# Pairwise max and min with one operand from PSUM, new filler on TensorE, single steps for q's copies, and a new order of all steps

## The chip, the cores and the metric

The kernel runs on the 8 cores of one Trainium2 chip. Every core computes 4 of the 32 sequences, and no core talks to another. The metric is device time in microseconds of the slowest core. Engines are named as in the profile: PE is TensorE, DVE is VectorE, ACT is ScalarE, POOL is GpSimd, SP is SyncE.

## The reference

One decoder layer over x of shape (32, 128, 128). A gated linear-recurrence mixer, a cross attention that keeps only the 32 largest scores of each query, and a quantised feed-forward part follow one another, each with a residual and a layer norm.

```python
x = layernorm(x + mixer(x))            # rmsnorm, conv of 4, silu, in_proj, chunked scan, head_mix, gate, out_proj, + residual
x = layernorm(x + xattn(x, ctx))
x = layernorm(x + ffn(x))              # 128 -> 512 -> 128, values and weights rounded and clipped

def xattn(queries, ctx):               # 16 heads of 8 channels, 128 keys
    scores = einsum('bhqe,bhke->bhqk', Q, K) / sqrt(8)
    top_vals, top_idx = top_k(scores, 32)          # max(16, 128 // 4)
    scores = full(-inf).at[..., top_idx].set(top_vals)
    return einsum('bhqk,bhke->bhqe', softmax(scores), V) @ Wo + bo
```

## The kernel before

**Units.** A core has 4 sequences of 16 heads. Two heads of one sequence are a *unit*, so there are 32 units, u = 0 to 31; sequence 0 has units 0 to 7, sequence 1 has 8 to 15, and so on. For unit u, PE multiplies q and masked k into the PSUM bank `ps_scores` (step `scores`, L1724), ACT copies the 128x256 scores to one of 8 slots of `sc_sb` in SBUF (`scores_copy`, L1327), and DVE finds the 32 largest of each row in four rounds of 8 (`top_round`, L848: MAX8 finds eight, MATCH_REPLACE8 strikes them out, for both heads). The step `top.n` is round n % 4 of unit n // 4.

**Highs and lows.** For units 1 to 30 the search is made shorter: `halves` (L900) takes, for two units at once (a *batch*, named by its first unit), the larger and the smaller of each pair of scores 64 apart, and writes them to `split`. Rounds 0 and 1 look at the 64 highs alone, rounds 2 and 3 at all 128. Both inputs come from `sc_sb`.

**After the search.** POOL subtracts the 32nd largest and the largest score (`gaps`, L786, and `falls`, L796). PE turns the gaps, ACT takes sign and square (`signs`), PE counts ranks (`rank`), ACT makes the barred mask (`barred`), PE adds it to the turned falls (`weigh`, `bar_rest`), ACT exponentiates (`exps`), PE multiplies with v (`times_v`). ACT also does the mixer's and the outputs' activations and copies, `q_copy` among them: it brings q to `qT` in four activations, one for each group of 32 rows. PE's `scores(u)` waits for the quadrant of q it reads.

**Order.** Nothing is scheduled at run time. One list, `ORDER`, names every step of all engines; each engine runs through it and issues its own steps, so only the order among one engine's own steps counts. Semaphores tie the engines together. An instruction that waits holds up everything behind it on its engine. The mixer of sequence 0 comes first, those of sequence 1 (group 1) and of sequences 2 and 3 (group 2) run between units.

**Bank use.** `scores(u)` writes the first 256 columns of `ps_scores` and waits only until the copy of unit u-1 is done, so up to 7 units can be copied ahead of DVE. `warm` and `idle` steps are matmuls whose results nobody reads; the tuples `WARM` and `IDLE` hold their counts: 69 and 56 in all. Of the 69, 33 come after L1520's wait at the very end.

Of the kernel before, what the change touches and what calls it, by code (L numbers as in the profile page):

```python
# [95 lines left out]
def head_masks():  # L96
# [14 lines left out]
    warm.0 setup_idents.0 squares.0 x_turn.0 setup.0 warm.1 rms.0 xs.0 xs_turn.0 warm.2 ctx_turn.0 warm.3 xn.0  # L111
    conv.0 setup_keys.0 wqc.0 warm.4 setup_marks.0 conv_exp.0 ctxT_copy.0 conv_cap.0 xT_copy.0 project_kv.0
    conv_sigmoid.0 warm.5 k_copy_low.0 silu.0 project_dt.0 project_values.0 dt_exp.0 bias.0 wqc_copy.0 dt_cap.0
    rope.0 softplus.0 kw.0 bias_copy.0 cum.0 rope_sum.0 mixer_residual.0 kw_copy.0 cap_cum.0 project_gate.0 vin.0
    decay.0 squares.1 warm.6 gate_exp.0 chunk_cum.0 decays.0 chunk_decay.0 gate_cap.0 ctx_turn.1 mk.0 state.0
    chunk_exps.0 setup_mix.0 rms.1 warm.7 seed.0 carry_cum.0 mk_copy.0 xs.1 carry.0 gate_sigmoid.0 raw_start.0
    setup_wo.0 squares.2 mix.0 xs_turn.1 warm.8 gated.0 rms.2 project_out.0 first_raw.0 xn.1 mixer_sum.0
    k_copy_high.0 warm.9 clip_xn.1 conv.1 mixer_rstd.0 ctxT_copy.1 first_scores.0 mixer_offset.0 xs.2 project_v.0
    x1.0 top.0 conv_exp.1 x1_turn.0 xs_turn.2 falls.0 x1T_copy.0 top.1 v_attn_copy.0 conv_cap.1 project_q.0 xn.2
    q_copy.0 clip_xn.2 top.2 scores.1 conv.2 top.3 scores_copy.1 gaps.0 conv_sigmoid.1 highs.1 lows.1 scores.2 top.4  # L120
    silu.1 conv_exp.2 falls.1 top.5 project_dt.1 project_values.1 scores_copy.2 top.6 dt_exp.1 scores.3 v_copy.1
    dt_cap.1 project_kv.1 softplus.1 top.7 rope.1 scores_copy.3 cum.1 k_copy_low.1 scores.4 highs.2 project_gate.1
    lows.2 turn_gaps.0 scores_copy.4 cap_cum.1 top.8 signs.0 decay.1 top.9 vin.1 gate_exp.1 decays.1 conv_cap.2
    mixer_residual.1 top.12 k_copy_high.1 scores.5 gate_cap.1 weigh.0 top.10 gaps.1 scores_copy.5 conv_sigmoid.2
    scores.6 chunk_cum.1 highs.4 idle.0 chunk_decay.1 idle.1 state.1 scores_copy.6 rank.0 chunk_exps.1 top.16
    gate_sigmoid.1 seed.1 silu.2 barred.0 lows.4 v_attn_copy.1 carry_cum.1 top.13 turn_gaps.1 carry.1 scores.7
    signs.1 idle.2 top.14 ctx_turn.2 bar_rest.0 mix.1 scores_copy.7 rank.1 falls.2 top.11 project_dt.2 exps.0
    barred.1 idle.3 top.15 gaps.2 weigh.1 mx_copy.1 top.20 dt_exp.2 bar_rest.1 gaps.3 turn_gaps.2 highs.6 exps.1
    gated.1 signs.2 top.17 project_out.1 top.24 rank.2 ctxT_copy.2 times_v.0 mixer_sum.1 barred.2 top.28
    mixer_mean.1 weigh.2 mixer_spread.1 dt_cap.2 top.18 bar_rest.2 turn_gaps.3 mixer_rstd.1 project_kv.2 signs.3  # L130
    mixer_offset.1 top.29 falls.3 x1.1 top.21 quantise_w1.0 exps.2 x1_turn.1 rank.3 top.19 weigh.3 x1T_copy.1
    softplus.2 top.22 project_q.1 barred.3 times_v.1 q_copy.1 times_v.2 lows.6 gaps.4 cum.2 scores.8 falls.4
    turn_gaps.4 top.25 scores_copy.8 residual.0 signs.4 top.23 scores.9 cap_cum.2 idle.4 top.26 bar_rest.3 decay.2
    rank.4 scores_copy.9 project_values.2 k_copy_low.2 gaps.5 top.30 scores.10 exps.3 highs.8 barred.4
    scores_copy.10 chunk_cum.2 turn_gaps.5 v_attn_copy.2 idle.5 chunk_decay.2 lows.8 v_copy.2 weigh.4 top.32 falls.5
    scores.11 signs.5 bar_rest.4 top.27 rank.5 exps.4 top.31 gaps.6 scores_copy.11 top.36 barred.5 scores.12 rope.2
    k_copy_high.2 turn_gaps.6 highs.10 weigh.5 lows.10 bar_rest.5 scores_copy.12 top.40 project_vT.0 signs.6
    project_gate.2 top.44 scores.13 chunk_exps.2 decays.2 rank.6 times_v.3 top.33 vin.2 scores_copy.13 times_v.4
    barred.6 top.34 gaps.7 gate_exp.2 scores.14 exps.5 falls.6 vT_copy.0 turn_gaps.7 top.37 idle.6 gate_cap.2
    weigh.6 top.35 state.2 bar_rest.6 gaps.8 signs.7 top.45 rank.7 seed.2 exps.6 falls.7 mixer_residual.2  # L140
    scores_copy.14 carry_cum.2 top.38 barred.7 falls.8 scores.15 gate_sigmoid.2 turn_gaps.8 carry.2 weigh.7 top.41
    signs.8 bar_rest.7 times_v.5 top.39 top.42 exps.7 gaps.9 mix.2 scores_copy.15 rank.8 times_v.6 falls.9 top.46
    barred.8 times_v.7 mx_copy.2 turn_gaps.9 top.43 gated.2 weigh.8 top.47 signs.9 bar_rest.8 highs.12 gaps.10
    rank.9 highs.14 exps.8 project_out.2 ctx_copy.0 top.48 barred.9 top.52 mixer_sum.2 turn_gaps.10 weigh.9 signs.10
    top.53 mixer_mean.2 bar_rest.9 gaps.11 rank.10 top.49 mixer_spread.2 falls.10 fold.0 lows.12 barred.10 falls.11
    top.56 exps.9 turn_gaps.11 mixer_rstd.2 weigh.10 top.50 signs.11 mixer_offset.2 bar_rest.10 idle.7 rank.11 x1.2
    top.51 times_v.8 top.60 gaps.12 barred.11 x1_turn.2 top.61 quantise_bias.0 turn_gaps.12 x1T_copy.2 idle.8
    exps.10 lows.14 project_q.2 signs.12 top.57 idle.9 quantise_w2.0 idle.10 idle.11 q_copy.2 top.54 rank.12
    weigh.11 bar_rest.11 top.58 idle.12 scores.16 times_v.9 top.55 scores_copy.16 barred.12 top.59 scores.17 gaps.13
    exps.11 top.62 times_v.10 falls.12 scores_copy.17 idle.13 turn_gaps.13 highs.16 falls.13 weigh.12 lows.16  # L150
    signs.13 scores.18 residual.1 top.64 idle.14 gaps.14 bar_rest.12 idle.15 top.68 rank.13 exps.12 idle.16 falls.14
    scores_copy.18 top.69 weigh.13 barred.13 inverse.0 turn_gaps.14 top.63 bar_rest.13 scores.19 top.65 signs.14
    gaps.15 times_v.11 top.66 times_v.12 falls.15 exps.13 scores_copy.19 rank.14 fold_copy.0 times_v.13 top.70
    barred.14 scores.20 highs.18 turn_gaps.15 weigh.14 scores_copy.20 lows.18 signs.15 bar_rest.14 top.67 scores.21
# [1828 lines left out]
```

## Time and profile before

| what | value |
| --- | --- |
| time of three runs | 134.73, 135.59, 135.96 us; median 135.59 |
| span of the profiled execution, slowest core | 130.4 us |
| spans of the 8 cores | 129.3 to 130.4 us |
| PE busy | 115.2 us (88%) |
| DVE busy | 115.5 us (89%) |
| ACT busy | 107.2 us (82%) |
| POOL busy | 77.4 us (59%) |
| DMA | 2.45 MB, nearly all in the first 8 us |

The span runs from the first to the last instruction on one core. Busy time is the union of an engine's records; records of neighbours overlap slightly, because instructions are pipelined, so what an instruction costs its engine is the distance from its start to the next start. A record of waiting names what ended an idle stretch.

### The profile page before, as it was taken

To read this page: it belongs to the slowest core of one execution; us is meant where nothing else is said; L and a number is where in the kernel's file an instruction comes from. 1 tells how busy PE (TensorE), PEld (TensorE's weight loads), DVE (VectorE), ACT (ScalarE), POOL (GpSimd) and SP (SyncE) were. 2 spreads that over 40 slices of the span, in tenths; PEclk is the share of its full clock that TensorE was granted. 3 is DMA by queue.
4 is the path that set the end of the run, shared out by engine and by line. 5 is a ranking of instruction groups with operands and counts; after the bars stand their busy time and mean duration, and the time that the engine had idled before them with its cause. 6 is when DMAs were issued, how large, how long until landed. Compare 5 with 4: busy or idle time off the path is not lost.

```text
span 130.4 us, 3314 instructions; the slowest of 8 cores (129.3 to 130.4 us)
## 1 busy us (share of the span) xinstructions
PE 115.2 (88%) x793; PEld 90.0 (69%) x793; DVE 115.5 (89%) x735; ACT 107.2 (82%) x350; POOL 77.4 (59%) x177
## 2 busy tenths in 40 slices
PE   5799988965788889798989999998989998797999
PEld 3477756744677568585778878686668966685777
DVE  5447578999999999999999999999999999999542
ACT  3267998997998999979988797989879999997641
POOL 7853464677759798775388824465765765741010
DMA  2892000000000000000000000000000000010001
GB/s 66 175 281 88 3 3 3 5 0 0 0 3 5 0 0 3 0 3 0 0 5 0 0 3 8 3 0 0 3 5 0 0 0 3 3 45 0 0 0 40
DMA packets 3068, 2.45 MB, mean 19 GB/s; under 512 B 229, under 2 KB 2794, under 8 KB 3050
## 3 DMA queue, kind: packets, MB, share of 16 engines
q1 hardware_dynamic: 2906, 2.18, 6.4%
q8 instruction: 6, 0.10, 0.3%
q14 instruction: 12, 0.10, 0.2%
q10 hardware_dynamic: 144, 0.07, 0.2%
HBM read 1.99 MB, written 0.26 MB: 17 GB/s over the span
## 4 chain that ended last, share of the span: by engine, by line
DVE 24%; PE 21%; issue 18%; ACT 18%; POOL 13%; DMA 4%; SPq 1%; POOLq 0%; ACTq 0%; DVEq 0%
DVE top L873 10%; DVE split L893 9%; POOL gap L792 4%; POOL fall L802 4%; PE ps_rank L1514 4%; DMA wts<-in_weights 4%; DVE split L906 4%; ACT barredT L1363 3%; PE ps_probsT L1514 3%; PE ps_scores L1514 3%; PE ps_b L1514 3%; PE ps_d L1514 2%; PE ps_rank L1746 2%; PE ps_ctx L1514 2%; ACT prT L1380 2%
## 5 line engine op out<-in xcount | busy, mean ns | idle before, releaser
L873 DVE MAX8 top<-split 128x8 f32<-128x64 f32 (+1 forms) x240 | 47.5, 245 | 0.1
L893 DVE MATCH_REPLACE8 split<-top,split 128x64 f32<-128x64 f32 (+1 forms) x180 | 40.2, 231 | 0.0
L792 POOL TENSOR_TENSOR gap<-sc_sb,top 128x256 f32<-128x256 f32 x31 | 21.0, 679 | 13.0 <-DVE top L873 12.9
L1514 PE MATMUL ps_scores<-kmaskT,qT 128*128 128x256 f32 x62 | 19.8, 401 | 2.0 <-ACT sc_sb L1103 1.1
L802 POOL TENSOR_TENSOR fall<-sc_sb,top 128x256 f32<-128x256 f32 x31 | 19.3, 632 | 1.7 <-PE ps_probsT L1514 1.4
L1514 PE MATMUL ps_probsT<-ident_sb,fall 128*128 128x128 f32 x124 | 19.8, 282 | 0.2
L1514 PEld LDWEIGHTS ps_probsT<-ident_sb,fall 128*128 128x128 f32 x124 | 16.3, 191 | 1.3 <-issue 0.9
L1746 PE MATMUL ps_rank<-ident_sb,gap 128*128 128x128 f32 x62 | 12.4, 282 | 4.7 <-ACT barredT L1363 3.5
L1514 PEld LDWEIGHTS ps_ctx<-vaug,prT 128*128 128x128 f32 x120 | 15.5, 191 | 0.4
L1363 ACT ACTIVATE barredT<-ps_rank,cst 128x256 bf16<-128x256 f32 x31 | 14.6, 472 | 1.2 <-PE ps_rank L1514 1.0
L1514 PE MATMUL ps_ctx<-vaug,prT 128*128 128x9 f32 x120 | 15.0, 243 | 0.0
L1354 ACT ACTIVATE signT<-ps_rank 128x256 bf16<-128x256 f32 x31 | 12.0, 386 | 3.1 <-PE ps_rank L1746 3.1
L906 DVE TENSOR_TENSOR split<-sc_sb 128x256 f32<-128x256 f32 (+1 forms) x32 | 13.7, 454 | 0.6 <-ACT sc_sb L1103 0.6
L893 DVE MATCH_VALUE_LOAD split<-top,split 128x8 f32 x180 | 14.3, 79 | 0.0
L1356 ACT ACTIVATE nonzeroT<-signT 128x256 bf16<-128x256 bf16 x31 | 12.9, 417 | 1.0
L1380 ACT ACTIVATE prT<-ps_probsT 128x256 f32<-128x256 f32 x31 | 11.6, 374 | 1.5 <-PE ps_probsT L1514 1.5
L1746 PEld LDWEIGHTS ps_rank<-ident_sb,gap 128*128 128x128 f32 x62 | 7.0, 142 | 8.3 <-issue 3.6
L1514 PEld LDWEIGHTS ps_scores<-kmaskT,qT 128*128 128x128 f32 x62 | 9.6, 190 | 4.0 <-issue 2.6
L1103 ACT ACTIVATE sc_sb<-ps_scores 128x256 f32<-128x256 f32 x31 | 11.8, 381 | 0.6 <-PE ps_scores L1514 0.2
L1514 PE MATMUL ps_ctx<-half 128*128 128x256 bf16 x56 | 9.6, 273 | 0.0
L1514 PE MATMUL ps_rank<-nonzeroT,by_nonzero 128*128 128x256 bf16 x31 | 8.6, 278 | 1.1 <-ACT nonzeroT L1356 1.0
L1514 PE MATMUL ps_rank<-signT,by_sign 128*128 128x256 bf16 x31 | 8.5, 275 | 0.6 <-ACT signT L1354 0.6
(339 smaller groups left out, 248.3 us busy)
## 6 DMA issues: line engine op xcount, KB each, us to landing
w_sb<-in_w SPq DMA_DIRECT2D x2, 256.0 KB
wts<-in_weights SPq DMA_DIRECT2D x2, 192.0 KB, 5.2
win_sb<-in_in_proj_w SPq DMA_DIRECT2D x1, 256.0 KB, 4.7
cst<-in_late SPq DMA_DIRECT2D x1, 204.5 KB, 5.3
x_sb<-in_x SPq DMA_DIRECT2D x1, 192.0 KB, 6.2
...
```

Of the source, the lines that this page charges most:

```text
L792: g_.tensor_tensor(gap[:, u % MARKS, :, :], sc_sb[:, s, :, :], top[:, s, :, TOPK - 1:TOPK].broadcast_to([P, HG, S]), ALU.subtract)\
L802: g_.tensor_tensor(fall[:, u % MARKS, :, :], sc_sb[:, s, :, :], top[:, s, :, 0:1].broadcast_to([P, HG, S]), ALU.subtract)\
L873: ins = v.max(top[:, s, j, 8 * r:8 * r + 8], left(j))
L893: ins = v.match_replace(after(j), top[:, s, j, 8 * r:8 * r + 8], left(j), TAKEN)
L906: v.tensor_tensor(split[:, p:p + n, :, at], sc_sb[:, s:s + n, :, 0:HALF], sc_sb[:, s:s + n, :, HALF:S], op).then_inc(q[made], 1)
L1103: return a.activation(out_, in_, ACT.Identity, bias=bias, scale=scale)
L1354: a.activation(signT[:, n, :], ps_rank[:, GAP_AT], ACT.Sign).then_inc(q["signs_made"], 1)
L1356: a.activation(nonzeroT[:, n, :], signT[:, n, :], ACT.Square).then_inc(q["nonzero_made"], 1)
L1363: a.activation(barredT[:, u % MARKS, :], ps_rank[:, RANK_AT], ACT.Relu, bias=rank_from)\
L1380: ins = a.activation(out_, in_, ACT.Exp, scale=SCALE)
L1514: return t.matmul(out_, lhsT, rhs, start=start, stop=stop)
L1746: ins = t.transpose(ps_rank[:, token(j)], gap[:, u % MARKS, j, :], ident)
```

## The change

1. `scores(u)` writes columns 0 to 255 for even u and 256 to 511 for odd u.
2. `halves` reads the left operand (scores 0 to 63 of each head) from `ps_scores`, both units of the batch at once, and the right operand still from `sc_sb`.
3. An even unit's `scores(u)` (and unit 31's) waits until highs and lows of the batch before are made. An odd unit's waits for the copy of unit u-1, as before.
4. `q_copy` is split in four steps, `q_first` to `q_fourth`, that can stand apart in the order.
5. Filler: `WARM` has 5 entries with 30 matmuls, none at the end; `IDLE` has 23 entries with 71.
6. `ORDER` is written anew for all engines.

```diff
-WARM = (8, 1, 2, 2, 3, 3, 7, 5, 3, 2, 3, 18, 3, 9,)
-TAIL_FROM = 10
-IDLE = (2,) * 28
+WARM = (13, 2, 6, 5, 4,)
+TAIL_FROM = 5
+IDLE = (4, 4, 4, 4, 4, 4, 2, 3, 2, 4, 4, 4, 2, 3, 1, 3, 4, 3, 2, 1, 4, 1, 4,)
...
+        def scores_at(u):
+            return slice(HG * S * (u % BATCH), HG * S * (u % BATCH + 1))
...
-                v.tensor_tensor(split[:, p:p + n, :, at], sc_sb[:, s:s + n, :, 0:HALF], sc_sb[:, s:s + n, :, HALF:S],
-                                op).then_inc(q[made], 1)
+                left = ps_scores[:, HG * S * (u % BATCH):HG * S * (u % BATCH + n)].rearrange(
+                    "p (u j s) -> p u j s", j=HG, s=S)
+                v.tensor_tensor(split[:, p:p + n, :, at], left[:, :, :, 0:HALF], sc_sb[:, s:s + n, :, HALF:S], op)\
+                    .then_inc(q[made], 1)
...
-                copy(sc_sb[:, u % SLOTS, :, :], ps_scores[:, 0:HG * S].rearrange("p (j s) -> p j s", j=HG))\
+                copy(sc_sb[:, u % SLOTS, :, :], ps_scores[:, scores_at(u)].rearrange("p (j s) -> p j s", j=HG))\
...
+                if split_in_two(u) and u % BATCH == 1:
+                    wait(t, q["scores_copied"], u - 1)
                 else:
-                    t.wait_ge(q["scores_copied"], u - 1)
-                mm(ps_scores[:, 0:HG * S], qT[:, b, quadrant, :],
+                    t.wait_ge(q["highs_made"], (u + 1) // BATCH)
+                    t.wait_ge(q["lows_made"], (u + 1) // BATCH)
+                mm(ps_scores[:, scores_at(u)], qT[:, b, quadrant, :],
```

The order is too long to print. What is used below, taken engine by engine:

- ACT before: `xn.2 q_copy.0 scores_copy.1 conv_sigmoid.1 conv_exp.2 scores_copy.2`. After: `xn.2 q_first.0 conv_exp.1 scores_copy.1 conv_sigmoid.1 q_second.0 q_third.0 q_fourth.0 scores_copy.2`.
- ACT after, ahead of `scores_copy.7`, and not so before: `mx_copy.1 exps.0 ctxT_copy.2 dt_exp.2 barred.1 mixer_sum.1`.
- ACT after, from `scores_copy.9` to `scores_copy.11`: `signs.4 v_copy.2 barred.4 k_copy_low.2 scores_copy.10 exps.4 v_attn_copy.2 signs.5 scores_copy.11`.
- DVE after, in all batches: highs directly followed by lows. Between the lows of one batch and the highs of the next stand: 4 rounds and one short scan (batch 2 to 4), 8 rounds and two scans (4 to 6), 10 rounds and one scan (6 to 8), 5 rounds and one short scan (8 to 10), 5 rounds (16 to 18), 7 rounds (24 to 26), and 8 to 11 elsewhere. From 8 to 10 it is `top.30 top.32 chunk_cum.2 top.27 top.31 top.36`. Before, highs and lows often stood apart; batch 12's highs, for one, were made four rounds ahead of its lows.
- PE after, at the start: 13 fillers, `x_turn.0`, 2, `xs_turn.0 ctx_turn.0`, 6, `project_kv.0 wqc.0`, 5, `project_dt.0`. Near the end `ffn_residual.2` stands ahead of `ffn_out.1`; before it stood behind it.
- ACT after, near the end: `signs.30` ahead of `last_exps.31`, and `attn_rstd.1` behind `exps.30`; before it stood behind `signs.28`.

## Rows read from the trace of the kernel before

**Rows 1.** Page, busy time of each engine, share of the span, and instructions
```profile
PE 115.2 (88%) x793; PEld 90.0 (69%) x793; DVE 115.5 (89%) x735; ACT 107.2 (82%) x350; POOL 77.4 (59%) x177
```
**Rows 2.** Span and mean granted TensorE clock of the slowest core
```profile
core 1: 130.4 us, clock 1.000
```
**Rows 3.** Windows, DVE alone: stretch, its length, busy (x), granted clock, DMA
```profile
21.50:118.90 97.40, 97.03 (x665) 1.00 0.01 3
```
**Rows 4.** Windows, all engines (PE, PEld, DVE, ACT, POOL busy) ahead of batch 10
```profile
19.00:47.58 28.58, 22.64 (x140) 17.67 (x140) 27.90 (x182) 25.80 (x82) 20.79 (x44) 1.00 0.01 2
```
**Rows 5.** Waits of DVE for the copied scores: us in total, times, longest
```profile
DVE split L906 <- ACT sc_sb L1103: 0.6, 2, 0.5
```
**Rows 6.** DVE groups by form: shapes, count, busy us, mean ns, idle before
```profile
L906 DVE TENSOR_TENSOR split<-sc_sb 128x256 f32<-128x256 f32 x28 | 12.7, 475 | 0.2 <-ACT sc_sb L1103 0.2
...
L1030 DVE TENSOR_SCALAR q<-x 128x128 f32<-128x128 f32 x2 | 0.5, 227 | 0.1
...
L927 DVE TENSOR_SCALAR xnp<-ps_rank 128x128 f32<-128x128 f32 x1 | 0.3, 293 | 0.6 <-PE ps_rank L1542 0.6
L522 DVE TENSOR_TENSOR xc<-z,zs 128x128 f32<-128x128 f32 x1 | 0.3, 293 | 0.7 <-ACT zs L1111 0.7
L948 DVE TENSOR_TENSOR ra<-ps_b,cst 128x128 f32<-128x128 f32 x1 | 0.3, 292 | 0.2 <-PE ps_b L1514 0.2
```
**Rows 7.** Timeline of DVE, 24 to 36 us: start, us, what
```profile
25.11 1.21 DVE L906 TENSOR_TENSOR split<-sc_sb 128x256 f32<-128x256 f32 x2
26.24 0.34 DVE L873 MAX8 top<-split 128x8 f32<-128x64 f32 x2
...
26.89 0.35 DVE L873 MAX8 top<-split 128x8 f32<-128x64 f32 x2
...
28.19 0.48 DVE L873 MAX8 top<-split 128x8 f32<-128x128 f32 x2
...
29.10 0.15 DVE L975 TENSOR_TENSOR_SCAN cdr<-keepc,cc 128x3 f32<-128x3 f32 x1
...
30.47 0.41 DVE L906 TENSOR_TENSOR split<-sc_sb 128x256 f32<-128x256 f32 x1
```
**Rows 8.** Timeline of POOL beside the first row of Rows 7
```profile
25.52 0.52 POOL L536 TENSOR_TENSOR vrot<-ra,rb 128x128 f32<-128x128 f32 x1
```
**Rows 9.** Timeline of ACT: q's four copies, then one unit's chores
```profile
19.57 1.51 ACT L1103 ACTIVATE qT<-ps_probsT,vec 32x128 f32<-32x128 f32 x4
...
46.05 0.45 ACT L1354 ACTIVATE signT<-ps_rank 128x256 bf16<-128x256 f32 x1
...
46.92 0.38 ACT L1380 ACTIVATE prT<-ps_probsT 128x256 f32<-128x256 f32 x1
47.20 0.38 ACT L1103 ACTIVATE sc_sb<-ps_scores 128x256 f32<-128x256 f32 x1
47.47 0.48 ACT L1363 ACTIVATE barredT<-ps_rank,cst 128x256 bf16<-128x256 f32 x1
```
**Rows 10.** Timeline, 0 to 21 us: first fillers, and one projection twice
```profile
1.05 1.89 PE L1514 MATMUL ps_d<-half 128*128 128x256 bf16 x8 [1.05 <-POOL half L620]
...
9.11 0.80 PE L1514 MATMUL ps_rank<-xc,win_sb 128*128 128x128 f32 x2
...
15.61 0.49 PE L1514 MATMUL ps_b<-wts,y 128*128 128x128 f32 x2
```
**Rows 11.** Timeline, 112 to 131 us: the end of the feed-forward part
```profile
125.30 0.69 DVE L1040 TENSOR_SCALAR hq<-ps_scores 128x512 bf16<-128x512 f32 x1 [1.42 <-PE ps_scores L1514]
...
126.48 0.39 PE L1514 MATMUL ps_d<-w2T,hq 128*128 128x128 bf16 x4
```
**Rows 12.** Timeline from 126.8 us: the last fillers and the last output step
```profile
126.70 3.44 PE L1514 MATMUL ps_rank<-half 128*128 128x256 bf16 x30
...
128.01 0.41 DVE L1011 TENSOR_SCALAR out_sb<-ps_d,mv,rs 128x128 f32<-128x128 f32 x1 [0.30 <-ACT rs L1136]
```
**Rows 13.** Waits of SP's queue: the last store's landing
```profile
SPq L242 <- DMA out<-out_sb: 1.2, 1, 1.2
```

More of the change, by code:

```diff
@@ L110 @@
 ORDER = [(step, int(n)) for step, n in (each.split(".") for each in """
[L111 to L154, printed above, removed]
@@ L160 @@
-    scores_copy.24 attn_out.0 signs.18 weigh.17 top.79 lows.20 attn_sum.0 bar_rest.17 rank.18 scores.25 lows.22
-    exps.17 idle.18 attn_mean.0 highs.22 gaps.19 idle.19 attn_spread.0 top.82 times_v.16 weigh.18 barred.18 top.88
-    scores_copy.25 turn_gaps.19 attn_rstd.0 scores.26 top.92 signs.19 bar_rest.18 attn_offset.0 times_v.17 top.83
-    rank.19 exps.18 top.93 scores_copy.26 gaps.20 barred.19 scores.27 top.86 x2.0 falls.19 turn_gaps.20 falls.20
-    signs.20 weigh.19 top.89 idle.20 clip_x2.0 scores_copy.27 bar_rest.19 top.87 rank.20 x2_round.0 scores.28 top.90
@@ L165 @@
-    gaps.21 barred.20 idle.21 idle.22 exps.19 falls.21 turn_gaps.21 top.94 weigh.20 signs.21 residual.2 bar_rest.20
-    hidden_bias.0 xq_turn.0 top.91 rank.21 exps.20 highs.24 xqT_copy.0 gaps.22 weigh.21 lows.24 barred.21 top.96
-    scores_copy.28 turn_gaps.22 scores.29 top.95 signs.22 hidden.0 top.100 gaps.23 bar_rest.21 rank.22
-    scores_copy.29 top.101 times_v.18 exps.21 falls.22 barred.22 times_v.19 top.97 h_round.0 turn_gaps.23 weigh.22
-    highs.26 clip_hidden.0 top.98 bar_rest.22 ffn_residual.0 signs.23 top.99 rank.23 exps.22 times_v.20 falls.23
@@ L175 @@
-    attn_residual.1 falls.26 oT_copy.1 top.113 barred.26 attn_out.1 falls.27 out_rstd.0 turn_gaps.27 top.114
-    weigh.26 signs.27 bar_rest.26 rank.27 top.115 exps.26 top.116 scores.31 attn_sum.1 gaps.28 barred.27 times_v.25
-    top.117 attn_mean.1 scores_copy.31 turn_gaps.28 out_offset.0 attn_spread.1 times_v.26 falls.28 top.118 signs.28
-    weigh.27 bar_rest.27 top.119 attn_rstd.1 rank.28 highs.30 exps.27 gaps.29 lows.30 barred.28 top.120 out.0
-    falls.29 turn_gaps.29 top.121 weigh.28 signs.29 neg_max.30 bar_rest.28 times_v.27 top.122 falls.30 exps.28
@@ new lines @@
+    top.89 top.87 top.90 highs.24 lows.24 top.94 top.91 top.96 idle.13 bar_rest.20 turn_gaps.21 xq_turn.0 scores.26
+    times_v.20 rank.21 weigh.21 bar_rest.21 turn_gaps.22 top.100 x2_round.0 barred.20 exps.20 signs.21 scores_copy.26
+    barred.21 xqT_copy.0 exps.21 signs.22 scores_copy.27 barred.22 hidden.0 scores.27 rank.22 ffn_residual.0 weigh.22
+    bar_rest.22 turn_gaps.23 times_v.21 scores.28 rank.23 weigh.23 attn_residual.1 bar_rest.23 scores.29 turn_gaps.24
+    times_v.22 ffn_out.0 rank.24 falls.22 gaps.22 gaps.23 falls.23 clip_hidden.0 falls.24 gaps.24 gaps.25 out_mean.0
@@ L187 @@
+    out_sum.1 out_rstd.2 out_sum.2 out.1 out.2 hidden.1 ffn_residual.1 idle.22 xq_turn.2 hidden.2 ffn_residual.2
+    ffn_out.1 ffn_out.2
     """.split())]
```

100 lines of the change are left out of this document (76 added, 24 removed).

## The prediction

> **What bounds the kernel.** I read the page's busy table first. DVE and PE stand level at 115 us [rows 1], so shares alone do not tell the bound. The windows of DVE do: between 21.5 and 118.9 us it is busy 97.03 of 97.40 us [rows 3]. For three quarters of the span DVE never rests, and what it is spared there comes off the end, one to one, as long as its inputs are on time. Ahead of 21.5 us lies the first sequence's mixer, a latency chain over all engines; behind 118.9 us lies the output chain. PE's 88% holds 125 filler matmuls and decides nothing as a sum. ACT is the second engine to watch: ahead of batch 10 it is busy 25.80 of 28.58 us, so it has 2.8 us to give there [rows 4]. The list of waits says that scores were late for DVE twice, 0.6 us in all [rows 5].
>
> All sums are made against the profiled execution, span 130.4 us. The median of the three runs is 135.59, that is 5.2 us more, which lie outside the span and which I leave as they are.
>
> **Highs and lows, the operand from PSUM.** There are 28 of 128x256 at a mean of 475 ns [rows 6] (and 4 of half the size). An undisturbed one takes 410 ns; two others together took 1.21 us, which is 1.13 us from start to next start, while POOL ran a tensor-tensor of its own at 25.52 [rows 7, 8]. So some are stretched when both engines read two inputs from SBUF, and the stretch is 28 x (475 - 410) = 1.8 us. The rows show that the two meet, not that one holds the other: if the stretch has another cause, the term is 0. I take -1.8 us, because the stretched ones lie where POOL is busiest and one clean piece after another where it is not.
>
> The Trainium skill (SBUF — State Buffer, Who interferes with whom) says that a VectorE instruction with two SBUF inputs contends with a GpSimd instruction that reads SBUF, and that one with at most one SBUF input outside the two-port modes does not. By that rule the whole stretch goes and the sum stands; without it, on an unlucky reading of the rows, the sum would be 1.8 us higher.
>
> Does PSUM itself cost something? Two tensor-tensors of 128x128 say no: `ra`, one operand from PSUM, 292 ns; `xc`, both from SBUF, 293 ns [rows 6]. Two tensor-scalars say yes: from PSUM 293 ns, from SBUF 227 ns, 66 ns more [rows 6]. I take 0, from the same operation, and keep 32 x 66 ns = 2.1 us as the other end.
>
> **The new wait.** Before, PE could run the scores up to 7 units ahead. Now `scores` of an even unit waits for DVE's lows of the batch before; behind it on PE are queued the turns, ranks and products of older units, and ACT, then POOL, wait for those. The round trip is: scores, copy, scores, copy. I cost a scores step at 0.6 us (estimate: 0.49 for a pair of 128x128 [rows 10], and 0.11, one late filler [rows 12], for the doubled columns) and a copy at 0.38 [rows 9]: about 2.0 us. DVE covers it with the rounds between lows and highs: rounds 0 and 1 cost 26.89 - 26.24 = 0.65 us each, round 2 costs 29.10 - 28.19 = 0.91 [rows 7], and round 3, the two MAX8 alone, 0.4. So the cover is:
> - 2 to 4: three of 0.65, one of 0.4, a short scan 0.1: 2.4 us.
> - 8 to 10: two of 0.65, one of 0.91, two of 0.4, scan 0.1: 3.1 us.
> - 16 to 18: four of 0.65 and one of 0.4: 3.0 us.
> - 24 to 26: 4.3 us. All others: 5.2 us or more.
>
> The bare trip is always covered. What may not be is ACT's other work, which it must do in order. A unit's chores are signs and square 46.92 - 46.05 = 0.87, exps 0.28, barred about 0.36, copy 0.27 by distance of starts [rows 9]. From `scores_copy.9` to `scores_copy.11` ACT has two signs (1.7), barred and exps (0.6), two copies (0.5) and five activations of the mixer's copies, 1.75 us at 0.35 each (estimate, between the 0.27 and 0.36 of these rows, since some are wider): 4.6 us, against 0.7 (highs and lows) + 3.1 = 3.8 us of DVE. Ahead of `scores_copy.7` six steps are now put that were not there, some 2 us, against 2.8 us of slack in the whole stretch [rows 4]. So in this early part ACT, not DVE, will set the pace at batches 6 and 10. I take 1.0 us of waits of DVE there (between 0, if ACT closes its own gaps, and 2.0, if all that DVE saves is lost again), and 0.3 us for the rest, where ACT's sums stay below DVE's.
>
> **q's copies apart.** The four take 1.51 us and stood ahead of the first scores [rows 9]. Only the first is needed for them: 1.1 us less, but conv_exp.1, two activations, about 0.6 us, now stands there. That is 0.5 us, and DVE waited for these scores 0.5 us at that place [rows 5]: -0.5 us; with the second wait, -0.6. Whether ACT's later copies of q hurt is in the 1.0 us above.
>
> **Start.** The fillers before run at 1.89 / 8 = 0.24 us each, at the end at 3.44 / 30 = 0.11 [rows 10, 12]: the trace prints a granted clock of 1.00 throughout [rows 2], yet the early matmuls go at half the pace of the late ones, as at the lower of the engine's two levels, 1.2 and 2.4 GHz. A projection took 0.80 us at 9.11 and 0.49 at 15.61 [rows 10]. With 13 fillers there is no gap up to `x_turn`, so the full pace may come earlier; one turn and one projection on the chain give 0.2 + 0.3. Against this, 5 slow fillers stand right ahead of `project_dt` and could delay it by up to 0.3. I take -0.3 (from +0.3 to -0.5).
>
> **End.** The last 30 fillers end at 130.14; the output step ends at 128.42, its store is issued after it and SP waits another 1.2 us for it [rows 12, 13]. Both end within some tenths of each other, so leaving out the fillers gives 0 to -0.2. `ffn_residual.2` is no longer between hq, ready at 125.99, and the last product at 126.48 [rows 11]: up to -0.4. Late `attn_rstd.1` and slower matmuls without fillers may take it back. I take 0 for the whole end (from -0.4 to +0.4). `idle` fillers, 71 for 56, lie in PE's gaps or delay it by 15 x 0.11 = 1.6 us spread over 100 us: nothing on DVE's path, if scores are early enough.
>
> **Sum.** -1.8 (stretch) + 0 (PSUM) - 0.6 (first scores) - 0.3 (start) + 1.0 + 0.3 (waits) + 0 (end) = -1.4. Span 129.0; with the 5.2 outside, 134.2 us.
>
> **Rivals.**
> - *The gain is eaten.* ACT is full up to batch 10, and there DVE waits for all it had saved: the waits are 2.3 us, not 1.3, and the start gives nothing. Then -1.8 - 0.6 + 2.3 = -0.1: 135.5 us. For it: 25.80 of 28.58 us. Against it: of the 1.8 us a part comes after batch 10.
> - *PSUM costs 66 ns a piece.* +2.1 on the sum: 136.3 us. For it: the tensor-scalar rows; against it: the tensor-tensor rows. The Trainium skill (VectorE: DVE Perf Modes, the TRN2 errata) has a table with 58 cycles fixed for SBUF to SBUF and 120 for PSUM to SBUF. By that table, at its 0.96 GHz, 32 instructions would cost 2.1 us more (an estimate from the page), and the kernel would end 0.7 us above the time before.
> - *Slower: the short covers break.* If at each of the four short covers ACT is late by one more unit's chores, signs, exps, barred and copy, 1.8 us, then what the cover leaves over the bare trip (0.4, 1.1, 1.0 and 2.3 us) falls short by 1.4, 0.7, 0.8 and 0: 2.9 us instead of 0.3. ACT then comes as late to batch 6, where it is full already: 0.7 more. Sum +3.3: 137.5 us. It decides when ACT reaches a copy more than 1 us after PE has made the scores. For it: PE, ACT and DVE now wait for each other in a ring. Against it: ACT has a tenth of its time free [rows 4].
> - *The stretch has another cause* and stays: 134.2 + 1.8 = 136.0 us.
>
> **Chances.** Forecast 0.52, gain eaten 0.22, PSUM cost 0.08, short covers 0.13, no stretch removed 0.05. The forecast's own range is 132.5 to 135.2: on one side no waits in the early part and the start's good end (-1.0, -0.2) and the end's (-0.4), on the other waits of 2 us (+1.0). The 8-in-10 range leaves out most of the slower rival and takes in the PSUM rival: 132.8 to 136.4. A measurement of this kernel tells about 1%, 1.36 us, from no change. Faster by over 1% means below 134.2, about the better half of the forecast and a little more: 0.47. Slower by over 1% means above 136.95: 0.13, the short covers. Within 1%: 0.40.
>
> **What would show it.** Right: the 28 highs and lows of 128x256 at 410 to 430 ns with none near 900; the first ones 0.5 us earlier after the first search step; DVE waits for `sc_sb` of 1 to 1.5 us, nearly all before batch 12; DVE still over 98% busy from there to the end of the search. Wrong: a mean above 450 ns (PSUM's price or another cause); waits over 2.5 us in total (the ring); a search that starts later than before; an end of more than 12 us behind the last MATCH_REPLACE8.

## The result and the profile after

| what | before | after |
| --- | --- | --- |
| time, median | 135.59 us (134.72 to 135.96, 5 executions) | 131.34 us (130.40 to 131.68, 5 executions) |
| ratio, 95% interval | | 0.9705 (0.9656 to 0.9755): faster |
| profiled execution, slowest span | 130.4 us | 128.6 us |
| cores that nothing holds up | 129.4 us | 127.8 us |
| DVE busy | 115.5 us | 113.6 us |
| ACT busy | 107.2 us | 108.4 us |
| PE busy | 115.2 us | 114.4 us |
| POOL busy | 77.4 us | 74.4 us |

The kernel is 4.25 us faster; 134.2 was predicted, with a range from 132.8. In every execution of the study, whatever the kernel, the time exceeds the span of its slowest core by 1.7 to 2.0 us. So an execution of the kernel before with a slowest span of 130.4 takes about 132.2 us, not 135.6. The profile of before had caught one of the short executions and the median was one of the long ones; only the spans of each execution show this. Beside the experiments the kernel before ran 57 times: in 15 of these all cores lay at 129.3 to 131 us and the time at 131.7 to 132.7, with a median of 131.97; in 42 one or more cores (80 of all 456) took 132.7 to 134.3 us while nearly all others stayed at 129.3 to 130.8. The ratio above is so one of long executions against those of the changed kernel, which has no such cores; against the short executions alone the changed kernel is only some 0.6 us faster. Where a ratio below is taken against the short executions of before, this is said. *Long cores* are from here on those of 132.7 us and more, all at a printed clock of 1.000; *undisturbed* cores are those that lie close to the value most cores share, 129.4 us before and 127.8 after.

Busy time and instructions of the changed kernel's page (compare [rows 1]):

```profile
PE 114.4 (89%) x769; PEld 86.7 (67%) x769; DVE 113.6 (88%) x735; ACT 108.4 (84%) x350; POOL 74.4 (58%) x177
```

The list of the changed kernel's cores in its profiled execution (compare [rows 2]):

```profile
core: us from the first to the last instruction, mean granted TensorE clock
core 0: 127.7 us, clock 1.000
core 1: 127.8 us, clock 1.000
...
core 4: 127.9 us, clock 0.983
core 5: 128.6 us, clock 0.977
...
```

The groups of DVE's instructions by form between its first MAX8 and its last MATCH_REPLACE8, changed kernel, core 1 (columns as in [rows 6]: count, busy us, mean ns, idle before and releaser):

```profile
L911 DVE TENSOR_TENSOR split<-ps_scores,sc_sb 128x256 f32<-128x256 f32 x28 | 10.4, 414 | 0.1
...
L911 DVE TENSOR_TENSOR split<-ps_scores,sc_sb 128x128 f32<-128x128 f32 x4 | 1.0, 282 | 0.0
...
L980 DVE TENSOR_TENSOR_SCAN carr<-fade,seeds 128x4 f32<-128x4 f32 x1 | 0.2, 167 | 0.2 <-POOL seeds L584 0.2
```

The 28 pieces (highs and lows of 128x256) are at 414 ns, from 475. The two spans above are those of core 1 here and of core 6 before. In [rows 3] DVE's busy stretch was read on the slowest core; on undisturbed cores the search follows from its two ends. The timeline of DVE, changed kernel, core 1 (start, us, instruction):

```profile
16.89 0.48 DVE L876 MAX8 top<-sc_sb 128x8 f32<-128x128 f32 x2
...
115.62 0.28 DVE L896 MATCH_REPLACE8 rest<-top,rest 128x128 f32<-128x128 f32 x1
...
125.32 0.41 DVE L1016 TENSOR_SCALAR out_sb<-ps_d,mv,rs 128x128 f32<-128x128 f32 x1
```

The same of the kernel before, on its core 6, which nothing holds up either:

```profile
16.85 0.48 DVE L873 MAX8 top<-sc_sb 128x8 f32<-128x128 f32 x2
...
117.68 0.28 DVE L893 MATCH_REPLACE8 rest<-top,rest 128x128 f32<-128x128 f32 x1
...
127.00 0.41 DVE L1011 TENSOR_SCALAR out_sb<-ps_d,mv,rs 128x128 f32<-128x128 f32 x1 [0.30 <-ACT rs L1136]
```

(The last MATCH_REPLACE8 ends at 117.96 before and at 115.90 after.) The start is equal (16.85 and 16.89). The search takes 117.96 - 16.85 = 101.1 us before and 115.90 - 16.89 = 99.0 after: -2.1. From there to the last output step it is 9.45 us before and 9.83 after, and to the end of the span 11.4 and 11.9: +0.5. Together -1.6: 129.4 to 127.8.

DVE's waits in the changed kernel, first MAX8 to last MATCH_REPLACE8, core 1. None is for `sc_sb`, and the first highs come 3.21 us after the first MAX8, for 3.66 before:

```profile
engine line waited for: us in total, times, longest us
DVE cum L980 <- ACT dt_ L1202: 0.5, 1, 0.5
DVE carr L980 <- POOL seeds L584: 0.2, 1, 0.2
```

### The profile page after: what moved, and what is told of

It is laid out like the page before. It is cut to its first block, busy times and chain, and to the rows that moved or that the text cites. A ratio compares the mean times of both kernels' runs of the same rounds, so it can differ in the third digit from the quotient of the medians.

```text
span 128.6 us, 3270 instructions; the slowest of 8 cores (127.6 to 128.6 us)
## 1 busy us (share of the span) xinstructions
PE 114.4 (89%) x769; PEld 86.7 (67%) x769; DVE 113.6 (88%) x735; ACT 108.4 (84%) x350; POOL 74.4 (58%) x177
## 4 chain that ended last, share of the span: by engine, by line
PE 47%; DVE 26%; ACT 13%; issue 7%; POOL 5%; ACTq 0%; POOLq 0%; DVEq 0%
DVE top L876 10%; DVE split L896 8%; PE ps_scores L1520 8%; PE ps_probsT L1520 8%; PE ps_ctx L1520 7%; PE ps_d L1520 6%; PE ps_rank L1520 5%; PE ps_rank L1757 4%; PE ps_b L1520 3%; ACT signT L1359 2%; PE ps_e L1520 2%; ACT nonzeroT L1361 2%; ACT barredT L1368 2%; DVE split L911 2%; PE ps_c L1520 2%
## 5 line engine op out<-in xcount | busy, mean ns | idle before, releaser
L795 POOL TENSOR_TENSOR gap<-sc_sb,top 128x256 f32<-128x256 f32 x31 | 19.4, 627 | 9.9 <-DVE top L876 9.9
L1520 PE MATMUL ps_probsT<-ident_sb,fall 128*128 128x128 f32 x124 | 20.4, 287 | 0.1
L1520 PE MATMUL ps_ctx<-vaug,prT 128*128 128x9 f32 x120 | 15.9, 242 | 0.0
L1108 ACT ACTIVATE sc_sb<-ps_scores 128x256 f32<-128x256 f32 x31 | 11.9, 383 | 1.7 <-PE ps_scores L1520 1.1
L1359 ACT ACTIVATE signT<-ps_rank 128x256 bf16<-128x256 f32 x31 | 11.9, 385 | 0.8 <-PE ps_rank L1757 0.4
L911 DVE TENSOR_TENSOR split<-ps_scores,sc_sb 128x256 f32<-128x256 f32 (+1 forms) x32 | 11.4, 398 | 0.1
L1520 PE MATMUL ps_ctx<-half 128*128 128x256 bf16 x71 | 10.7, 273 | 0.0
```

What stands on the lines that cost most here:

```text
L795: g_.tensor_tensor(gap[:, u % MARKS, :, :], sc_sb[:, s, :, :], top[:, s, :, TOPK - 1:TOPK].broadcast_to([P, HG, S]), ALU.subtract)\
L911: v.tensor_tensor(split[:, p:p + n, :, at], left[:, :, :, 0:HALF], sc_sb[:, s:s + n, :, HALF:S], op)\
L1359: a.activation(signT[:, n, :], ps_rank[:, GAP_AT], ACT.Sign).then_inc(q["signs_made"], 1)
L1520: return t.matmul(out_, lhsT, rhs, start=start, stop=stop)
```

## What lies outside the span: fillers at the end

The first idea was that the fillers behind the last output cost time that the span doesn't show. It was tried from both sides.

**Fillers back behind the changed kernel's last product.**

```diff
-WARM = (13, 2, 6, 5, 4,)
+WARM = (13, 2, 6, 5, 4, 30,)
-    ffn_out.1 ffn_out.2
+    ffn_out.1 ffn_out.2 warm.5
```

> The changed kernel with the 30 filler products put back behind its last product. Theory A (what lies outside the slowest core's span, about 5 us before and about 1.7 us now, hangs on those fillers): the span stays within 1 us of the changed kernel's, all cores show a granted clock near 1.0, and the time goes up by 2.4 to 3 us, to about 134. Rival B (the time outside the span went with the new order or the new start, and end fillers cost nothing, as the prediction took them): no change, 131.3 within 0.5.

Measured: 130.89 us (129.75 to 132.18, 10 executions); 0.9886 (0.9843 to 0.9929) of the short executions of before.

**The kernel before without its last 30 fillers.**

```diff
-WARM = (8, 1, 2, 2, 3, 3, 7, 5, 3, 2, 3, 18, 3, 9,)
+WARM = (8, 1, 2, 2, 3, 3, 7, 5, 3, 2, 3, 0, 0, 0,)
```

> The kernel before, with none of the 30 filler products in its last part (18 after the sums of the last block's outputs, 3 and 9 behind the last output steps). Theory A (they lie outside the span and cost time there): 132.5 to 133.2, with the time outside the slowest span down from about 5 us to about 1.7. Rival B (they cost nothing): 135.6 within 0.5. Between them (134 to 135): part of the outside time goes with something else of the change.

Measured: 134.9 us (131.53 to 135.73, 10 executions), ratio 0.9996 (0.9959 to 1.0033). The end fillers cost nothing that these runs can tell: theory A fell, and the prediction's 0 for them holds. But the single executions of these runs showed the real pattern, the long cores told of above. In the expectations of the next section I wrote 11 of 19 executions; it is 12 of 19.

## The start: a gap ahead of the first transpose

In [rows 10] a filler takes 0.24 us at the start. In the profiled execution of before the pace doubled somewhere between 7 and 10.7 us, at another time on each core (last on core 1, the slowest). A core on which it came later still would be a long one.

**One number of the kernel before.**

```diff
-WARM = (8, 1, 2, 2, 3, 3, 7, 5, 3, 2, 3, 18, 3, 9,)
+WARM = (13, 1, 2, 2, 3, 3, 7, 5, 3, 2, 3, 18, 3, 9,)
```

> The kernel before with 13 fillers for 8 at the very start, and nothing else. The runs so far show that the time outside the slowest span is 1.8 to 2.0 us for every kernel, and that in 11 of 19 executions of the kernel before one or more cores have a span of 132.8 to 133.8 us while the others stay at 129.3 to 130.6. Theory G (on those cores TensorE reaches its fast pace several us late, because the idle 0.98 us between the 8 fillers and the first transpose spoils the start): no core over 131 in any execution, median 131.3 to 132. Rival H (the long cores come from another part of the old order, such as the search or the DMAs): long cores as often as before, median near 135. Under both the undisturbed cores stay at 129.0 to 129.8.

Measured: 131.86 us (131.50 to 132.53). In 10 executions no core is over 130.8. Against the short executions of before the ratio is 0.9994 (0.9968 to 1.0019). So five fillers more take nothing off the cores that were well, and take the long cores away: 131.86 for 135. That is some 3 of the 4.25 us. In its profile the pace had doubled by 7 us on all cores, and PE no longer idles ahead of the first transpose.

**The reverse in the changed kernel.**

```diff
-WARM = (13, 2, 6, 5, 4,)
+WARM = (8, 2, 6, 5, 4,)
```

> The changed kernel with 8 fillers for 13 at the very start: the idle stretch ahead of the first transpose is back. Theory G: long cores come back, 2.5 to 4 us over the 127.8 of the others, in a third or more of the executions; median between 131 and 135. Rival H: no core over 130.5, and the time as that of the changed kernel, 131.3 within 0.5.

Measured: 130.28 us (129.91 to 130.64, 4 executions), no core over 128.9. Theory G missed here: the 13 are not what the changed kernel needs. With 8 the fast pace came between 7 and 9.5 us on all cores of the profile, and none lost it in the start. Its start has other fillers too, 6 and 5 ahead of the projections where the old one had at most 3 in a place, and these may carry it over the gap; no run took them out one by one. So the gap alone doesn't decide, and I read it as the density of the whole start.

**Fewer fillers at the start of the kernel before.** First 2 for 8:

```diff
-WARM = (8, 1, 2, 2, 3, 3, 7, 5, 3, 2, 3, 18, 3, 9,)
+WARM = (2, 1, 2, 2, 3, 3, 7, 5, 3, 2, 3, 18, 3, 9,)
```

> The kernel before with 2 fillers for 8 at the very start, to have a profile in which the pace comes late. Theory G: long cores in every execution, and on them fillers and projections run at half pace (0.21 to 0.24 us a filler) until 12 us or later, with the first MAX8 2 to 4 us later than the 16.8 to 17.9 of the kernel before; time 135 to 136. Rival H: long cores as often as before, and their first MAX8 no later than the others'.

Measured: 133.37 us (131.77 to 135.67, 8 executions), long cores in 4 of 8 executions, 1.0012 (0.9991 to 1.0033) of the short ones: no worse than 8. With 2 PE even idles 2.27 us ahead of the first transpose, for 0.98, and the pace still doubled between 7 and 10.4 us in the profile. So six fillers there, ahead of a gap, bring nothing that shows. Then none up to the first convolution:

```diff
-WARM = (8, 1, 2, 2, 3, 3, 7, 5, 3, 2, 3, 18, 3, 9,)
+WARM = (0, 0, 0, 0, 0, 0, 7, 5, 3, 2, 3, 18, 3, 9,)
```

> The kernel before without any of the 18 fillers ahead of the first sequence's convolution (8, 1, 2, 2, 3, 3 become 0), to see a late fast pace in a profile. Theory G (the 3.4 to 4.4 us of a long core are a start in which TensorE comes to its fast pace one or more steps of its grant later): every execution has long cores, 132.5 or more, and on them projections of 128x128 x2 take 0.80 us where the kernel before takes 0.49 from 9 to 11 us on, with the first MAX8 2 us or more later; time 134.5 to 136. Rival H (long cores come from a later part of the program): first MAX8 near 17.5 on the long cores too.

Measured: 135.14 us, every core long in both executions:

```profile
core: us from the first to the last instruction, mean granted TensorE clock
core 0: 132.9 us, clock 1.000
...
core 4: 132.1 us, clock 1.000
...
core 6: 133.2 us, clock 1.000
```

Its timeline of PE and of DVE, core 6 (start, us, instruction, idle before and its releaser):

```profile
9.30 1.06 PE L1514 MATMUL ps_b<-xc,win_sb 128*128 128x128 f32 x4
10.29 1.22 PE L1514 MATMUL ps_c<-kmaskT,vec 32*128 32x256 f32 x2
...
13.30 1.70 PE L1514 MATMUL ps_d<-half 128*128 128x256 bf16 x7
...
18.07 0.49 PE L1514 MATMUL ps_d<-half 128*128 128x256 bf16 x3
...
20.68 0.48 DVE L873 MAX8 top<-sc_sb 128x8 f32<-128x128 f32 x2
```

Seven fillers take 1.70 us at 13.30; at the fast pace they take 0.93 (the next trace has both). On the eight cores the pace doubles between 14.8 and 17.7 us. The first MAX8 comes at 20.68 for 16.85: 3.8 us, all of them in the start. Here, too, the printed clock is 1.000; the list of cores does not show a slow start, and the length of equal fillers does.

A long core with the *unchanged* start of before stands in the trace of the next section's kernel. PE on its core 0, and then DVE's first MAX8:

```profile
10.45 1.22 PE L1518 MATMUL ps_c<-kmaskT,vec 32*128 32x256 f32 x2
...
13.47 1.70 PE L1518 MATMUL ps_d<-half 128*128 128x256 bf16 x7
...
15.78 0.71 PE L1518 MATMUL ps_d<-half 128*128 128x256 bf16 x5
...
20.04 0.47 DVE L875 MAX8 top<-sc_sb 128x8 f32<-128x128 f32 x2
```

and on its core 4, in the same execution:

```profile
9.67 0.69 PE L1518 MATMUL ps_c<-kmaskT,vec 32*128 32x256 f32 x2
...
11.28 0.93 PE L1518 MATMUL ps_d<-half 128*128 128x256 bf16 x7
...
16.86 0.48 DVE L875 MAX8 top<-sc_sb 128x8 f32<-128x128 f32 x2
```

The same program, the same execution: core 4 has the fast pace at 9.67, core 0 only after 13.47 (its next five fillers, at 15.78, take 0.71, the fast pace), and its search begins 3.2 us later. That is the size of the shorter kind of long core, 132.7 to 133.3 for 129.4. Only the start is compared here: the whole span of this core, 149.1 us for 142.4, also holds a fall of the clock late in the search and longer waits for scores. Of the unchanged kernel no long core was profiled. The Trainium skill (TensorE: Matmul & The Clock Gate, What's actually happening) says that activity releases the slow clock and that the watch on it runs freely, so that the moment depends on where it stands when the kernel starts. These rows agree that cores with equal work turn at different times. In the start of before, with none up to the first convolution the turn came at 14.8 to 17.7 us, with 2 or 8 at the very start at 7 to 10.7 in these profiles and later on the long core above, with 13, which close the gap, by 7.

## The search: operand, waits and order

**The operand back to SBUF**, order, waits and column blocks as in the changed kernel:

```diff
-                v.tensor_tensor(split[:, p:p + n, :, at], left[:, :, :, 0:HALF], sc_sb[:, s:s + n, :, HALF:S], op)\
+                v.tensor_tensor(split[:, p:p + n, :, at], sc_sb[:, s:s + n, :, 0:HALF], sc_sb[:, s:s + n, :, HALF:S], op)\
```

> The changed kernel with the pairwise max and min reading both halves from sc_sb again; order, waits and PSUM columns stay those of the change. Theory C (two operands in SBUF cost the pieces their stretch while other engines use SBUF): the 32 pieces come back to a mean of about 475 ns from 415, 28 x 60 ns = 1.7 us, of which the search has all: span and time up by 1.2 to 1.9 us, to about 132.8. Rival D (the stretch came from what ran beside the pieces in the old order): mean stays about 415 ns and the time within 0.4 us of the changed kernel's.

Measured: 133.77 us (133.48 to 133.89), spans of undisturbed cores 131.0: +3.2 us, more than theory C gave. Its groups on core 3:

```profile
L911 DVE TENSOR_TENSOR split<-sc_sb 128x256 f32<-128x256 f32 x28 | 14.3, 550 | 0.0
...
L911 DVE TENSOR_TENSOR split<-sc_sb 128x128 f32<-128x128 f32 x4 | 1.4, 388 | 0.0
```

The pieces don't go back to 475 but to 550 ns: 28 x (550 - 414) = 3.8 us and 4 x (388 - 282) = 0.4. DVE waits for nothing at `sc_sb`. The search takes 102.7 us for 99.0, and the end gives 0.6 back. POOL pays as well, its gaps take 655 ns for 627.

The same place in both timelines, here with the operand in SBUF:

```profile
61.73 0.61 POOL L795 TENSOR_TENSOR gap<-sc_sb,top 128x256 f32<-128x256 f32 x1
...
61.89 1.07 DVE L911 TENSOR_TENSOR split<-sc_sb 128x256 f32<-128x256 f32 x2
```

and in the changed kernel, core 1:

```profile
59.60 0.61 POOL L795 TENSOR_TENSOR gap<-sc_sb,top 128x256 f32<-128x256 f32 x1
...
59.75 0.74 DVE L911 TENSOR_TENSOR split<-ps_scores,sc_sb 128x256 f32<-128x256 f32 x2
```

Taken one by one, the pieces show how the stretch arises. Before (core 6), 6 of 28 take over 600 ns and hold 1.68 of the 1.73 us of stretch; here (core 3) 11 do, with 3.7 of 3.8 us. Every one of these 17 began while an instruction of POOL was under way, and each is longer than 414 ns by what POOL's had still to run, less 0.13 us (192 ns over with 324 left, 527 over with 659 left). The others that began behind POOL had 0.2 us or less to wait, or came behind an instruction that was tiny or itself held up. A piece that begins first keeps its 405 to 420 ns, and then POOL's instruction is often the longer one (a gap of 1.05 us for the usual 0.62). In the changed kernel 26 of the 28 pieces overlap POOL and none takes over 425 ns. So one waits for the other, and the operand from PSUM ends it. In the new order 11 pieces for 6 would have POOL to wait for, so the operand is worth 3.2 us there, and the order would be bad without it.

**The order alone**: with this and the old wait and the same 256 columns for all scores.

```diff
-            return slice(HG * S * (u % BATCH), HG * S * (u % BATCH + 1))
+            return slice(0, HG * S)
...
-                if split_in_two(u) and u % BATCH == 1:
-                    wait(t, q["scores_copied"], u - 1)
                 else:
-                    t.wait_ge(q["highs_made"], (u + 1) // BATCH)
-                    t.wait_ge(q["lows_made"], (u + 1) // BATCH)
+                    t.wait_ge(q["scores_copied"], u - 1)
```

> The changed kernel with the operand from sc_sb, the scores of all groups in the same 256 columns of PSUM and the old wait of a scores product for the copy of the group before: what is left of the change is the new order, the four steps of q's copies and the fillers. Theory E (the new waits for highs and lows cost nothing, as the waits of VectorE show): the same as the run with the SBUF operand alone, within 0.3 us. Rival F (the two column blocks let ScalarE's copies run closer and so carry part of the gain): slower than that run by over 0.5 us. Against the kernel before: about 2.8 us faster (0.9 at the start, 2.4 outside the span, less 1.2 at the end, and some of the search).

Measured: 134.02 us (133.21 to 135.21), undisturbed cores 131.4, beside 131.0 above. The new waits and blocks cost nothing; the 0.4 us are one more stretched piece, 12 for 11 (4.2 us of stretch for 3.7). Against the short executions of before it is slower, 1.0129 (1.0044 to 1.0215). Of the 2.8 us that I expected off the time before, 2.4 rested on theory A, which was wrong, and the search became slower, not faster.

**The operand alone**: the kernel before with operand, blocks and waits of the change, but its own order. Left as it was, that order can't run (scores of a batch would stand ahead of the lows that they wait for, on engines that wait for each other), so 16 scores steps and 13 copies that came too early are moved behind the step that they need, and `lows.12` ahead of `highs.14`.

```diff
-                v.tensor_tensor(split[:, p:p + n, :, at], sc_sb[:, s:s + n, :, 0:HALF], sc_sb[:, s:s + n, :, HALF:S],
+                v.tensor_tensor(split[:, p:p + n, :, at], left[:, :, :, 0:HALF], sc_sb[:, s:s + n, :, HALF:S], op)\
...
-    scores.3 v_copy.1 ... scores.4 highs.2 project_gate.1 lows.2
+    scores.3 v_copy.1 ... highs.2 project_gate.1 lows.2 scores.4
```

> The kernel before with the operand from PSUM, the two column blocks and the new waits, in the old order: only the scores products and copies that would wait for a later step are moved behind it, and lows.12 ahead of highs.14. The 28 pieces of 128x256 at 415 ns as in the changed kernel. Theory K (the operand pays by itself, what the order adds is little): span of the undisturbed cores 129.4 - 1.7 = 127.7, plus at most 0.5 of waits. Rival L (without a new order the ring of waits eats it: scores now come right ahead of their use): VectorE waits 1.5 us or more for sc_sb, span 129 or more. Cores 3.4 us longer appear as in the kernel before, since its start is unchanged.

Measured: 150.23 us (149.31 to 151.03); undisturbed cores 142.4. Rival L, and far beyond what I gave it. Its waits, core 4, and its pieces:

```profile
DVE split L910 <- ACT sc_sb L1107: 12.1, 7, 3.0
...
L910 DVE TENSOR_TENSOR split<-ps_scores,sc_sb 128x256 f32<-128x256 f32 x28 | 11.1, 418 | 11.7 <-ACT sc_sb L1107 11.7
```

The pieces are at 418 ns, so PSUM's part works in both orders; DVE then waits 12.1 us for scores that come late seven times. My moves are the smallest, not the best, so 12 us is no bound for a patched order, and a better one with this operand was not tried. As built here, neither part pays alone: order 131.4, operand 142.4, both 127.8, neither 129.4.

**q's copies together again** in the changed kernel (`q_second`, `q_third`, `q_fourth` right behind `q_first` in each group, nothing else moved):

```diff
-    q_first.0 conv_exp.1 scores_copy.1 conv_sigmoid.1 q_second.0 q_third.0 q_fourth.0 scores_copy.2
+    q_first.0 q_second.0 q_third.0 q_fourth.0 conv_exp.1 scores_copy.1 conv_sigmoid.1 scores_copy.2
```

> The changed kernel with the second, third and fourth copy of q right behind the first in each group, as before. Theory M (the prediction's term, -0.5 to -0.6 us for the first group): scores_copy.1 starts 1.1 us later, VectorE waits 0.4 to 0.7 us for sc_sb ahead of the first highs, and the undisturbed cores go from 127.8 to 128.2 to 128.5. Rival N (VectorE has other work to take, so the step is hidden): within 0.15 of 127.8, waits for sc_sb under 0.1.

Measured: 130.92 us (130.37 to 131.74); undisturbed cores 128.6 for 127.8: +0.8. DVE's waits on core 6 name it:

```profile
DVE split L910 <- ACT sc_sb L1107: 1.5, 2, 1.0
```

Theory M, somewhat above its size. The first highs come 4.18 us after the first MAX8, for 3.21.

**No fillers in the search:**

```diff
-IDLE = (4, 4, 4, 4, 4, 4, 2, 3, 2, 4, 4, 4, 2, 3, 1, 3, 4, 3, 2, 1, 4, 1, 4,)
+IDLE = (0,) * 23
```

> The changed kernel without any of its 71 filler products between the start and the end. Theory O (they keep TensorE's clock up in a search in which it is busy nine tenths of the time anyway; taking them out leaves the granted clock at 0.98 or more up to the end chain): undisturbed cores within 0.3 of 127.8, the end chain slow on more cores, time 131.3 to 132.2. Rival P (without them the clock falls in the search, turns and scores come late and VectorE waits): granted clock below 0.9 in several stretches, span up by 2 us or more.

Measured: 132.07 us, five of the six executions from 131.4 to 132.2 with cores from 127.4 to 130.5 us; the sixth took 137.0. The granted clock by fortieths of the span, core 0 and then core 5:

```profile
PEclk9999999977999999959999999999999999995995
...
PEclk9999999985999999999999999999999999999999
```

On seven of the eight cores it falls in the search, once or a few times. Core 0, hit more than once, is at 129.8; core 5, hit once, ends at 127.4, about the least that any core of the changed kernel took, but its search also began 0.7 us early, at 16.23. In the two profiled executions of the changed kernel no core's clock falls once the search is under way. Between theory O and P: the 71 fillers buy no speed that shows on an undisturbed core, but keep the clock up in the search. The slowest core's span is 129.7 in the median with them and 130.3 without, over the five executions.

## What the changed kernel still loses, and a faster version

The changed kernel again, beside the last runs:

> The changed kernel as it is, on the chip and beside the runs of the next kernel. 131.3 within 0.5; undisturbed cores 127.8; in most executions one core at 129.5 to 130 with a mean granted clock of 0.95 to 0.96, and no core above 131.

Measured: 131.59 us (130.94 to 131.70). In 8 of its 9 executions in all the slowest core is at 129.2 to 130.0, 1.4 us or more over the 127.8. The granted clock by fortieths of the span on core 0 of this run (129.9 us):

```profile
PEclk9997579999999999999999999999999999999955
```

and PE's timeline there:

```profile
7.13 0.71 PE L1520 MATMUL ps_d<-half 128*128 128x256 bf16 x5
8.85 0.49 PE L1520 MATMUL ps_rank<-xc,win_sb 128*128 128x128 f32 x2 [1.01 <-DVE xc L525]
...
11.59 1.22 PE L1520 MATMUL ps_scores<-kw,wts 128*128 128x256 f32 x2
12.61 1.06 PE L1520 MATMUL ps_d<-half 128*128 128x256 bf16 x4
...
123.69 0.54 PE L1520 MATMUL ps_scores<-xqT,w1T 128*128 128x128 bf16 x4 [0.46 <-ACT xqT L1108]
124.02 0.74 PE L1520 MATMUL ps_d<-x,ident 128*128 128x128 f32 x2
```

This core had the fast pace by 4.4 us, then waited 0.53 and 1.01 us, and from 11.6 to about 17.5 us runs at 1.2 GHz again (four fillers 1.06 for 0.60 on core 3). Its first MAX8 comes at 18.37. At the end it falls once more behind an idle 0.46 us, and the pair `ps_d<-x,ident` takes 0.74 for 0.44. Both times PE had stood idle a little ahead of the fall. Idle time alone doesn't decide: core 3 of the same execution came to the fast pace 0.9 us later, then waited 1.72 us ahead of the same projection, and kept it.

**Fillers in these gaps**: 4 more ahead of the first input projection, 5 ahead of the last `on_turn`, 4 ahead of the last hidden product.

```diff
-WARM = (13, 2, 6, 5, 4,)
+WARM = (13, 2, 6, 9, 4,)
-IDLE = (..., 4, 1, 4,)
+IDLE = (..., 4, 1, 4, 4, 5,)
-    bar_rest.30 on_turn.2
+    bar_rest.30 idle.24 on_turn.2
-    idle.22 xq_turn.2 hidden.2
+    idle.22 xq_turn.2 idle.23 hidden.2
```

> The changed kernel with 13 fillers more: 4 ahead of the first input projection (where cores that had reached the fast pace by 4.3 us stood idle for 1.6 us, fell back to a granted 0.5 to 0.7 between 10 and 16 us and started the search 0.9 us late), 5 ahead of the last on_turn and 4 ahead of the last hidden product (idle 0.57 and 0.46 us; some cores run their last products at half pace, 0.63 for 0.39 us). Theory I (what is left between the cores' 127.8 and the slowest core's 129.6 is TensorE's clock falling in these gaps): slowest span 127.8 to 128.3, time 129.6 to 130.2. Rival J (the clock falls for another reason, or the fillers delay the products behind them): 131.3 within 0.5, or slower.

Measured: 129.69 us (129.66 to 130.66, 6 executions); five of six lie within 0.05 us. Its cores:

```profile
core: us from the first to the last instruction, mean granted TensorE clock
core 0: 127.8 us, clock 0.994
...
core 4: 127.8 us, clock 1.000
core 5: 127.9 us, clock 1.000
```

In one execution two cores still showed 0.967 and 128.9. The end on its core 4:

```profile
121.78 0.60 PE L1520 MATMUL ps_ctx<-half 128*128 128x256 bf16 x4
122.41 0.40 PE L1520 MATMUL ps_scores<-xqT,w1T 128*128 128x128 bf16 x4
122.64 0.44 PE L1520 MATMUL ps_d<-x,ident 128*128 128x128 f32 x2
```

The product starts at 122.41, as without the fillers (122.45 on core 3 of the run above): they fit in the idle stretch. Against the short executions of before the ratio is 0.9847 (0.9798 to 0.9895), and against its median of 135 us it is 5.3 us less.

**The same with a later but uniform pace:**

```diff
-WARM = (13, 2, 6, 9, 4,)
+WARM = (8, 2, 6, 7, 4,)
```

> The kernel with fillers in the gaps of the changed one, but 8 for 13 at the very start and 7 for 9 ahead of the first input projection. With 8, all cores came to the fast pace between 7.7 and 9 us, none early enough to lose it in the gap ahead of the projection. Theory I: no core above 128.5, 129.8 to 130.1. Rival: the later pace costs the start 0.3 us or more, 130.3 to 130.6.

Measured: 130.03 us (129.97 to 130.08), no core over 128.3. It is 0.3 us behind the other and showed no outlier in 4 executions.

## Why the prediction was wrong

The step that failed is its second paragraph: the 5.2 us "which lie outside the span and which I leave as they are". Outside the span lie 1.7 to 2.0 us. The other 3.3 us were long cores that the profiled execution didn't have, a cost that the prediction held fixed, and the change takes them away. Forecast span 129.0 plus 1.8 would have been 130.8; measured were 131.34, with the falls of the clock that the changed kernel has of its own (+1.8 us on the slowest core, against some 0.7 on before's short executions).

- *The stretch, -1.8*: right, also in its cause. 28 x (475 - 414) = 1.7 and the four small ones 0.1. The runs add that a piece waits out the POOL instruction under way, and that the rows of before understate what the operand is worth in the new order, 3.2 us.
- *PSUM's price, 0*: right. 414 ns is the clean 410, and 282 ns for 128x128. The table in the Trainium skill (VectorE: DVE Perf Modes, the TRN2 errata), by which the 32 pieces would cost 2.1 us more (an estimate from its 58 and 120 cycles), is not borne out here for a tensor-tensor with one operand in PSUM.
- *First scores, -0.6*: right in mechanism; taking the split back costs 0.8.
- *Waits, +1.3*: wrong. None for `sc_sb`; the 0.7 us for `cum` and `carr` are the mixer's, and they stand beside the 0.6 that went. My sum of ACT's work between two copies counted the steps that the new order adds and probably missed those that it takes out of the way; no run shows which.
- Something I had not in the sum: two 128x4 and 128x8 scans took 672 and 573 ns before and 167 and 154 after, -0.9, and other scans and `cdr` together 0.8 more. The two nearly cancel.
- *Start, -0.3*: 0 on the cores that are well; on the others it is the 3.3 us. I had seen the half pace in [rows 10] and priced one turn and one projection, but had not asked what happens if the pace comes later on one of 8 cores, whose slowest sets the time.
- *End, 0* (-0.4 to +0.4): +0.5 on undisturbed cores. Its cause stays open.

By its own terms the forecast of the span, -1.4, stands against -1.6 measured. Part of this closeness is luck: waits that were 1.3 us too dear offset a start and an end that came out 0.3 and 0.5 us worse than forecast, and waits of the mixer that no term held. (The low end of the forecast's own range adds up to 132.6, not 132.5.) None of the rivals happened: the ring of waits held up nothing. It is a real danger all the same, as the operand in the old order showed.

## What to carry to other kernels

When the median and the profiled execution differ by more than the profile's own offset, look at the spans of all cores in all executions before summing anything: the slowest of 8 cores sets the time, and a rare delay on one core is a common delay of the kernel. Read the pace of equal fillers at the start on every core. In this kernel it paid to keep TensorE dense from the first instruction up to the first real chain, and to fill idle stretches of half a microsecond in the start and in the end chain with just as much as fits. Taking one operand of a DVE instruction from PSUM freed it from waiting for POOL, but it ties the buffer's release to the reader, so it needs an order that was made for it.

## What the runs showed beyond that

- The list of cores prints a granted clock of 1.000 for cores that run at half pace up to 13.5 us or later. It records a fall once the fast pace has been reached (0.950), not a late start.
- Long cores have two sizes, 132.7 to 133.3 and 133.6 to 134.3 us. Why there are two stays open; no profile of the second was taken.
- An early fast pace can be worse than a late one: of the cores that reached it by 4.5 us and then idled, several fell back and began the search 0.9 to 1.5 us late; those that reached it at 7 to 9.5 us all began it on time, by 17.3 us.
- A max or min of 128x256 with both inputs in SBUF took 475 ns in one order and 550 ns in another, with one input in PSUM 414 to 418 in all.
